# W_proj made ternary first, W_fc used straight from the ring of ternary tiles

### Which function is being tuned?

```python
def attn(x, W_q, W_kv, W_o):                    # x: 8 x 2048 x 2048, 16 heads of 128
    q, kv = (x @ W_q.T), (x @ W_kv.T)           # reshaped to heads
    qf, kvf = fft(q), fft(kv)                   # each divided by its l2 norm over the head
    kvf = cumsum(kvf, axis=1)
    return real(ifft(qf * kvf)) @ W_o.T

def ternary(w):                                 # groups of 64 along the rows
    s = clip(mean(abs(w_bf16), 64), 1e-8, None)
    return clip(round(w_bf16 / s), -1, 1) * s

def ffn(x, W_fc, W_proj):                       # W_fc 8192 x 2048, W_proj 2048 x 8192
    h = square(relu(x @ ternary(W_fc).T))
    return rms_norm(h) @ ternary(W_proj).T

x = x + layernorm(attn(layernorm(x), W_q, W_kv, W_o))
x = x + layernorm(ffn(layernorm(x), W_fc, W_proj))
```

### Which lines change?

W_proj's 64 tiles are made first, W_fc's after them. Attention has a slot in each step from the fourth on (60), the projection keeps 16, and the first product of group 0 has 56 slots; the second product has none. In group 0, TensorE reads 56 of the 64 W_fc tiles straight from the ring `tw` in the slot after they were made; the first 8 tiles, made during the projection, come through the chunk ring from DRAM and are spread among the others (`fc_order`). All tiles are still stored, since the later groups read them. A ring buffer is loaded again only when its tile was stored and, for those 56, used. The x3 loads of groups 1 and 2 both stand in the second product of group 0, two per chunk and then one per chunk. In group 0 the second product waits once for all 64 squares.

```diff
--- before.py
+++ after.py
@@ -49,16 +49,45 @@
 
 def a_slot(n):
 
-    return (n - 4) // 5 * 4 + (n - 4) % 5 if n >= 4 and (n - 4) % 5 != 4 else None
-
-
-def fc_slot(g, m):
-    return 64 + m // 4 * 3 + m % 4 if g == 0 and m % 4 != 3 else None
-
-
-def pj_slot(g, c):
-
-    return 112 + c if g == 0 and c < 19 else None
+    return n - 4 if n >= 4 else None
+
+
+NA = NSTEP - 4
+I0 = NA + NTT
+NPRE = I0 - 68
+LASTI = 131
+
+
+def fc_order(g):
+
+
+
+
+    if g:
+        return [(None, m, False) for m in range(NM)]
+    order, pre = [], 0
+    for i in range(I0, LASTI + 1):
+        order.append((i, i - 68, True))
+        if pre < NPRE and (i - I0) * NPRE >= pre * (NM - NPRE):
+            order.append((None, pre, False))
+            pre += 1
+    return order
+
+
+def fc_use(t):
+
+    for s, (i, m, direct) in enumerate(fc_order(0)):
+        if direct and m == t - 64:
+            return s + 1
+    return None
+
+
+def chunk_no(g, i):
+
+    n0 = NPRE // 2 + 32
+    if g:
+        return n0 + 64 * (g - 1) + i
+    return i if i < 32 else NPRE // 2 + i - 32
 
 
 def build_nc():
@@ -208,12 +237,11 @@
 
             return tile.rearrange("p (k q) -> p k q", q=P)
 
-        def chunk_used(e, n):
-
-            g, i = n // 64, n % 64
+        def chunk_used(e, g, i):
+
             d, kc = (i - 32) // 8, (i - 32) % 8
             if i < 32:
-                e.wait_ge(s_f, 80 * g + 2 * i + 2)
+                e.wait_ge(s_f, 80 * g + 1 + [m for _, m, _ in fc_order(g)].index(2 * i + 1))
             elif kc == 7:
                 e.wait_ge(s_f, 80 * g + 64 + 4 * d + 4)
             else:
@@ -342,7 +370,7 @@
                         h = pe.matmul(bk(BB[w % 7]), qvb[g % 2][:, o:o + P], wof[t][:, c * T:(c + 1) * T],
                                       start=(t == 0), stop=(t == NK - 1))
                     h.then_inc(s_b, 1)
-                tern_pair(48 + tt)
+                tern_pair(NA + tt)
 
 
             def ffn_bank(u):
@@ -353,26 +381,30 @@
                     pe.wait_ge(s_y, (58, 59, 60, 61, 62, 64)[u])
                 return bk(FB[u % 6])
 
-            def chunk_wait(n):
+            def chunk_wait(g, i):
+                n = chunk_no(g, i)
                 pe.wait_ge(s_ch[n % 4], NDMA * (n // 4 + 1))
                 return ring[n % 4]
 
             for g in range(NG):
                 x3 = x3T[g % 2]
                 pe.wait_ge(s_x3T[g % 2], NDMA * NK * (g // 2 + 1))
-                for m in range(NM):
-                    u, n = 80 * g + m, 64 * g + m // 2
-                    w = chunk_wait(n)
+                for s, (slot, m, direct) in enumerate(fc_order(g)):
+                    u = 80 * g + s
+                    tern_pair(slot)
+                    if direct:
+                        pe.wait_ge(s_tpr, 64 + m + 1)
+                        w = tw[(64 + m) % WRING]
+                    else:
+                        w = chunk_wait(g, m // 2)[:, m % 2 * 2048:(m % 2 + 1) * 2048]
                     b = ffn_bank(u)
                     for k in range(NK):
-                        o = m % 2 * 2048 + k * P
+                        o = k * P
                         h = pe.matmul(b, w[:, o:o + P], x3[:, k * T:(k + 1) * T], start=(k == 0), stop=(k == NK - 1))
                     h.then_inc(s_f, 1)
-                    tern_pair(fc_slot(g, m))
                 for d in range(4):
                     for kc in range(8):
-                        n = 64 * g + 32 + 8 * d + kc
-                        w = chunk_wait(n).rearrange("p (r k j) -> p r k j", r=4, j=P)
+                        w = chunk_wait(g, 32 + 8 * d + kc).rearrange("p (r k j) -> p r k j", r=4, j=P)
                         for tt in range(4):
                             u = 80 * g + 64 + 4 * d + tt
                             if kc == 0:
@@ -380,8 +412,8 @@
                             b = bk(FB[u % 6])
                             for k8 in range(8):
                                 k = 8 * kc + k8
-                                if tt == 0:
-                                    pe.wait_ge(s_h2, 64 * g + k + 1)
+                                if tt == 0 and (g or k == 0):
+                                    pe.wait_ge(s_h2, 64 * g + k + 1 if g else 64)
                                 o = k * T + tt * P
                                 h = pe.matmul(b, h2[:, o:o + P], w[:, :, k8, :], start=(k == 0), stop=(k == NM - 1))
                             if kc == 7:
@@ -401,13 +433,12 @@
                                                   start=(k == 0), stop=(k == NM - 1))
                                 if kc == 7:
                                     h.then_inc(s_gram, 1)
-                        tern_pair(pj_slot(g, 8 * d + kc))
 
 
         def vector_program(ve):
             def tern(i):
 
-                if i is None or i < 3:
+                if i is None or not 3 <= i < NTERN + 3:
                     return
                 t = i - 3
                 if t % 2 == 0:
@@ -539,7 +570,7 @@
                 if tt:
                     x2_make(tt - 1)
                 nmr(tt, ln2, mv2[tt % 2], r2[tt % 2], nm2[tt % 2])
-                tern(48 + tt)
+                tern(NA + tt)
                 if tt:
                     nmr(tt - 1, ln3, mv3[(tt - 1) % 2], r3[(tt - 1) % 2], nm3[(tt - 1) % 2])
             x2_make(15)
@@ -571,16 +602,14 @@
                 ln4_out(i)
 
             for g in range(NG):
-                for m in range(NM):
-                    f = 64 * g + m
-                    ve.wait_ge(s_fr, 80 * g + m + 1)
+                for s, (slot, m, _) in enumerate(fc_order(g)):
+                    f = 64 * g + s
+                    tern(slot)
+                    ve.wait_ge(s_fr, 80 * g + s + 1)
                     ve.tensor_tensor(h2[:, m * T:(m + 1) * T], rt[f % 3], rt[f % 3], op=ALU.mult).then_inc(s_h2, 1)
-                    tern(fc_slot(g, m))
                     if g and m % 8 == 7 and m < 32:
                         ln4(4 * (g - 1) + m // 8)
                 for d in range(4):
-                    for kc in range(8):
-                        tern(pj_slot(g, 8 * d + kc))
                     i = 4 * g + d
                     for tt in range(4):
                         u = 80 * g + 64 + 4 * d + tt
@@ -714,8 +743,8 @@
                 for c in range(4):
                     se.activation(yb[tt % 2][:, c * T:(c + 1) * T], bk(BB[(64 + 4 * tt + c) % 7]), AF.Identity,
                                   bias=nm2[tt % 2], scale=r2[tt % 2]).then_inc(s_y, 1)
-                tern_abs(48 + tt)
-                tern_sign(48 + tt)
+                tern_abs(NA + tt)
+                tern_sign(NA + tt)
                 if tt:
                     x3_make(tt - 1)
             x3_make(15)
@@ -735,23 +764,20 @@
                 se.activation(x2b[i % 2], x2b[i % 2], AF.Identity, bias=nm4[j]).then_inc(s_x2p, 1)
 
             for g in range(NG):
-                for m in range(NM):
-                    u, f = 80 * g + m, 64 * g + m
+                for s, (slot, m, _) in enumerate(fc_order(g)):
+                    u, f = 80 * g + s, 64 * g + s
+                    tern_abs(slot)
+                    tern_sign(slot)
                     se.wait_ge(s_f, u + 1)
                     if f >= 3:
                         se.wait_ge(s_h2, f - 2)
                     se.activation(rt[f % 3], bk(FB[u % 6]), AF.Relu).then_inc(s_fr, 1)
-                    tern_abs(fc_slot(g, m))
-                    tern_sign(fc_slot(g, m))
                     if g and m % 8 == 7 and m < 32:
                         ln4_rstd(4 * (g - 1) + m // 8)
                 if g == 0:
                     for i in range(2):
                         se.wait_ge(s_x2st[i], 8 * NDMA)
                 for d in range(4):
-                    for kc in range(8):
-                        tern_abs(pj_slot(g, 8 * d + kc))
-                        tern_sign(pj_slot(g, 8 * d + kc))
                     for tt in range(4):
                         u = 80 * g + 64 + 4 * d + tt
                         se.wait_ge(s_b4, 16 * g + 4 * d + tt + 1)
@@ -766,7 +792,9 @@
             def tern_load(t):
                 if t >= WRING:
                     tstored(gp, t - WRING)
-                gp.dma_start(out=tw[t % WRING], in_=(w1t[t] if t < 64 else w2t[t - 64])
+                    if fc_use(t - WRING):
+                        gp.wait_ge(s_f, fc_use(t - WRING))
+                gp.dma_start(out=tw[t % WRING], in_=(w2t[t] if t < 64 else w1t[t - 64])
                              ).then_inc(s_tl[t % WRING], NDMA)
 
             def tern_move(i):
@@ -776,7 +804,7 @@
                 t = i - 4
                 if 0 <= t < NTERN:
                     gp.wait_ge(s_tpr, t + 1)
-                    gp.dma_start(out=(w1s[t] if t < 64 else w2s[t - 64]), in_=tw[t % WRING]
+                    gp.dma_start(out=(w2s[t] if t < 64 else w1s[t - 64]), in_=tw[t % WRING]
                                  ).then_inc(s_tst[t % WRING], NDMA)
                 if WRING <= i + 1 < NTERN:
                     tern_load(i + 1)
```

(37 more changed lines are left out.)

### Where does the old version spend its time?

How to read it: one execution, slowest core, us unless ns; L and a number is a source line. 1 busy time by engine, 2 the same in 40 slices (tenths; PEclk the granted TensorE clock), 3 DMA queues, 4 the chain that set the end, 5 groups by cost and what they waited for, 6 DMA issues and landing times.

```text
span 3153.6 us, 39910 instructions; the slowest of 8 cores (3120.7 to 3153.6 us)
## 1 busy us (share of the span) xinstructions
PE 2781.9 (88%) x14336; PEld 1351.4 (43%) x14336; DVE 1129.2 (36%) x1616; ACT 1081.4 (34%) x1265; POOL 171.1 (5%) x316
## 2 busy tenths in 40 slices
PE   3699999988976666887879999999999999999994
PEld 2345454533432333444434444444444444444442
DVE  4567777764657344554330211000210000210001
ACT  4577677753546444564320221000221000220001
POOL 0001111110000011111000000000000000000000
PEclk9699999999998878898999999999999999999997
DMA  9266667665898999999994564544664444754442
GB/s 213 85 124 140 137 140 150 143 145 153 247 238 238 215 185 204 233 230 200 194 226 145 191 223 147 166 155 146 202 205 149 140 147 147 229 185 147 142 142 103
DMA packets 211869, 548.13 MB, mean 174 GB/s; under 512 B 45664, under 2 KB 62048, under 8 KB 201440
## 3 DMA queue, kind: packets, MB, share of 16 engines
q1 hardware_dynamic: 161376, 335.84, 36.6%
q0 software_dynamic: 48000, 192.96, 28.8%
q10 hardware_dynamic: 2304, 16.78, 1.6%
HBM read 511.97 MB, written 117.44 MB: 200 GB/s over the span
## 4 chain that ended last, share of the span: by engine, by line
PE 68%; DMA 15%; DVE 6%; ACT 5%; issue 4%; SPq 2%; ACTq 0%; DVEq 0%; POOL 0%; POOLq 0%
PE pall L386 25%; PE pall L369 22%; PE pall L290 14%; DMA arena<-w2t 5%; DMA w2s<-arena 4%; PE pall L242 2%; SPq L904 2%; ACT arena L609 2%; PE pall L400 2%; DMA arena<-qvs 1%; DVE small L527 1%; DVE arena L522 1%; ACT arena L715 1%; DMA arena<-w2s 1%; PE pall L342 1%
## 5 line engine op out<-in xcount | busy, mean ns | idle before, releaser
L386 PE MATMUL pall<-arena 128*128 128x512 bf16 x4096 | 913.5, 381 | 29.5 <-DMA arena<-w2s 17.2
L369 PE MATMUL pall<-arena 128*128 128x512 bf16 x4096 | 899.0, 382 | 33.9 <-DMA arena<-w1s 33.9
L369 PEld LDWEIGHTS pall<-arena 128*128 128x128 bf16 x4096 | 403.9, 99 | 520.6 <-issue 48.3
L386 PEld LDWEIGHTS pall<-arena 128*128 128x128 bf16 x4096 | 397.2, 98 | 487.7 <-issue 40.0
L290 PE MATMUL pall<-arena 128*128 128x512 bf16 x2048 | 491.6, 384 | 20.8 <-ACT arena L648 12.2
L577 DVE TENSOR_TENSOR arena<-arena 128x512 bf16<-128x512 bf16 x256 | 108.6, 425 | 717.6 <-ACT arena L743 717.0
L609 ACT ACTIVATE arena<-arena 128x2048 bf16<-128x2048 bf16 x128 | 245.1, 1914 | 303.9 <-DMA arena<-w2t 287.0
L743 ACT ACTIVATE arena<-pall 128x512 bf16<-128x512 f32 x256 | 150.6, 592 | 522.9 <-PE pall L369 522.9
L590 DVE BATCH_NORM_STATS2 small<-pall 128x6 f32<-128x512 f32 x64 | 44.6, 699 | 766.0 <-PE pall L386 765.9
L760 ACT CAST arena<-pall 128x512 bf16<-128x512 f32 x64 | 36.8, 586 | 792.1 <-DVE small L590 792.1
L290 PEld LDWEIGHTS pall<-arena 128*128 128x128 bf16 x2048 | 197.8, 99 | 243.1 <-issue 35.3
(11 more groups left out here) (56 smaller groups left out, 1398.1 us busy)
## 6 DMA issues: line engine op xcount, KB each, us to landing
arena<-w1s SPq DMA_DIRECT2D x128, 1024.0 KB, 5.8
arena<-w2s SPq DMA_DIRECT2D x128, 1024.0 KB, 6.0
arena<-w1t POOLq DMA_DIRECT2D x64, 512.0 KB, 8.0
w1s<-arena POOLq DMA_DIRECT2D x64, 512.0 KB, 4.4
arena<-w2t POOLq DMA_DIRECT2D x64, 512.0 KB, 12.2
w2s<-arena POOLq DMA_DIRECT2D x64, 512.0 KB, 12.1
arena<-xn ACTq DMA_DIRECT2D x16, 1024.0 KB, 9.7
arena<-xn SPq DMA_DIRECT2D x16, 1024.0 KB, 9.1
```

Of the source, the lines that this page charges most:

```text
L369: h = pe.matmul(b, w[:, o:o + P], x3[:, k * T:(k + 1) * T], start=(k == 0), stop=(k == NK - 1))
L386: h = pe.matmul(b, h2[:, o:o + P], w[:, :, k8, :], start=(k == 0), stop=(k == NM - 1))
```

### What were the times without the change?

| | |
|---|---|
| time, median of 3 runs | 3138.99 us (3138.62 to 3145.0) |
| profiled execution, its own time and span | 3155.18 us, span 3153.6 us (core 6) |
| cores, that execution | 3120.7 to 3153.6 us, granted clock 0.949 to 0.954 |
| PE, DVE, ACT, POOL busy | 88%, 36%, 34%, 5% |
| first product, all groups (L369) | 4096 matmuls, 899.0 us busy |
| second product, all groups (L386) | 4096 matmuls, 913.5 us busy |
| share of the chain that ended last: loads of W_proj tiles, stores of W_proj tiles | 5%, 4% |

### What happened to the run time?

Faster: a run takes 2.4% less time than it did.

The changed kernel takes 3066.37 us (lowest 3064.16) against 3141.99 us before; the ratio is 0.9756, interval 0.9734 to 0.9777. Its profiled execution has spans of 3032.4 to 3065.9 us and granted clocks of 0.964 to 0.970.

What follows compares the result with a forecast made beforehand. Making weights ternary was taken to pace group 0's feed-forward, then a ring-buffer loop its first product. First product -68, second -67, attention +10, start -5: about -130 us, so 3012 us, range 2972 to 3060.

Steps and rivals of the forecast that it cites:

- the mechanism that it gave for each of the two products: Group 0's feed-forward: most chunk loads leave the first product, a ring-buffer loop paces it; the second no longer waits for weights.
- the second product of group 0: Feed-forward of group 0: with no tiles made there, it falls from 305 to about 238 us, -67 us.
- the loop that paces the first product of group 0: Load, Abs and Sign, Relu and square, VectorE passes, matmuls: 5.5 to 6 us a slot, 335 us against 403.
- TensorE's work: First product of group 0: floor of 64 x 3.48 for matmuls and 56 x 0.9 for sums, about 273 us.
- what the DMA engines can move: First product of group 0: some 5.5 us of DMA work per tile, about the same pace as the loop.
- the prediction's turn: First product, four slots: load about 10, Abs and Sign 3.9, Relu and square 1.0, VectorE 3.7, matmuls 3.5; 22 to 24 us.
- 56 slots of ScalarE at 4.6 us: First product of group 0: ScalarE's floor, two passes of 1.91 and a Relu of 0.59 per slot, 275 us.
- The trigger: First product: a ring buffer comes free only when TensorE has used it, about one slot before Abs wants the next tile.
- The prediction's way to the other side: First product: TensorE waits a store and load every second slot, 9 us a slot, some 500 us; about 3,170 us; slower 0.04.
- TensorE's sums alone: Attention: 12 more tiles made there cost about 10 us on TensorE, busy over 0.9.
- The start: Start of group 0's feed-forward: gains 5 us, as the first tile needs no chunk.

### Why was the prediction wrong?

The prediction said 3012 us, range 2972 to 3060; the kernel took 3066. The direction was right, and so was the mechanism that it gave for each of the two products. Of a forecast gain of 130 us, 76 came.

**The main cause of the gain** is that the second product of group 0 no longer makes or awaits weights: from the start of that product to the last matmul of all it is 1670.8 us before and 1603.6 us after, 67.2 us, where the prediction had 67. Before, TensorE stood idle for 44.6 us in that product and spent 18.8 us on sums; after, it is never idle there. Moving 11 of its 19 tiles into attention, without any other part of the change, already gave 51.0 us of this.

**The step that failed most** is the loop that paces the first product of group 0. The prediction had a turn of 22 to 24 us for four slots, 5.5 to 6 us a slot, and so 335 us; the product took 364.9. That a loop through too few buffers sets the pace was right: with ten buffers in place of six, and loads issued four tiles further ahead, the same work takes 306.7 us and the kernel 3002.5 us, though loads land no sooner (8.2 us). So the pace of the changed kernel came neither from TensorE's work (forecast 273 us, busy 275 us with ten buffers) nor from what the DMA engines can move (share 0.77, and 0.95 with ten buffers).

Mis-sized was the turn. The trace shows two. The short one, load to load by way of Abs, Sign, Relu and VectorE, takes 17.7 us for three slots, 5.9 us a slot, which is what was forecast. The long one goes by way of the pair's sum and takes 28.7 us for four slots, 7.2 us a slot. It holds what the prediction's turn had left out: the sum, 3.57 us at half clock, some 3.5 us in which GpSimd issues a store and then holds the next load back, and in other turns the matmuls of a second, interspersed step (7.81 us for both). On average the slots took 6.5 us (364.9 / 56), and 12.3 us of the product are one wait for the first chunk, which the prediction had not counted there. It also took 403 us as the product's time before, that of the slowest core; the mean was 391. So the 42 us that are missing in the table are about 12 from this base, 12 from the chunk and 18 from the loop. A slip without effect: 56 slots of ScalarE at 4.6 us are 258 us, not 275.

**The trigger was half right.** The prediction had a buffer come free when TensorE has read it. In the trace GpSimd waits 3.4 us for that and 252.6 us for the tile's product, ahead of the store that it issues before each load. Putting the load ahead of the store is no way out: each load then waits for the landing of the store issued just before it, a slot takes 8.4 us and the kernel 3169.89 us. What the wait for the product costs where it stands is open; no run took the stores off GpSimd's queue. The prediction's way to the other side had 3170 us as well, at 9 us a slot, but by another wait, a store and a load every second slot; that the two times agree is chance.

**The first product gained by the chunk loads that left.** It is 26.4 us shorter with 8 more tiles. The 28 chunk loads that no longer run beside it are worth 36.0 us: put back, unread, they make it 400.9 us, with tile loads at 9.7 instead of 7.9 us and stores at 7.3 instead of 4.5.

**Attention was priced by TensorE's sums alone**, 10 us for 12 more tiles. It grew by 25.4, and by 25.6 in the kernel before with 60 slots in attention as the only change. The sums are 10.4 of these (12 x 0.87; 0.87 is half of the 1.74 us between the start of a pair's sum and the start of what follows it). On core 0 another 7.5 us are waits for the copy of a fold, 13 instead of 7 (16.3 against 8.8 us), and 4.4 us one wait for ScalarE that was not there before. The rest, some 3 us, is open. Taking most of Sign out of attention changed nothing, 698.1 against 697.5 us; so ScalarE's load is not the cause. Taking 49 us of sums off TensorE gave back 27.6 us, and ScalarE then waited 37.1 us for tile loads: attention is close to the limit of six buffers too. That the sums now miss the gaps where they had hidden the fold's copy was read in the timeline and not tested. Folding W_o grew by 3.2 us, unforeseen; it grew by 3.0 with the slots of attention as the only change, and why is open.

**The start** gained 15.4 us instead of 5, since the first tile needs no chunk; the wait of 12.3 us for the first chunk, one step later, took most of it back.

Sum of the misses: 42 in the first product, 15 in attention, 3 in the fold, less 10 at the start and 1 in the projection, 49 us by the mean of the cores. By the slowest core's time it is 54.

Loads here land in 8.2 us and stores in 4.6. The Trainium skill, "DMA: Bandwidth & Descriptors", section "Anatomy of one DMA — SWDGE (gpsimd) path", fits a transfer issued by GpSimd as 2.0 us plus its bytes over 436,000 per us, which for 512 KB is 3.2 us, an estimate. A tile load reads 1 MB of float32, for which the same fit gives 4.4 us, also an estimate. These traces differ, and the measured landings decide; the same loads took 11.5 and the stores 9.2 us with chunk loads beside them, so other traffic is one cause, and how much of the rest it explains no run here shows.

### What carries over to other kernels?

Where a ring of buffers goes through several engines, add up the whole loop, from load issue to load issue, by every path it can close on, with the waits and the half-clock matmuls in it. Divide each by the number of slots after which it closes (three and four here, with six buffers and each load issued one slot ahead), not by the number of buffers. If that is above the busiest engine's work per tile, buffers and not engines are what to add, until the next wait sets the pace; here it was the landing of stores. Before the order on an issuing queue is turned to remove a long wait, ask what each transfer will stand behind afterwards. Work that is spread more densely may fill the engine's time and still cost more than its own length: here 12 more tiles cost 25.4 us where their sums take 10.4.

### What did the runs show of the hardware?

A store of 512 KB issued by GpSimd ahead of a load landed in 4.6 us (median, DMA share 0.77); issued half a microsecond behind a load, in 7.1 us, while that load landed in 6.3, although the DMA engines were less busy (141 against 178 GB/s). With ten buffers stores stood half a microsecond behind loads as well and landed in 9.0 us, at a share of 0.95. DMA issues with the load put first, 1060:1500 of core 7, size and median us to landing:

```profile
w1s<-arena POOLq DMA_DIRECT2D x51, 512.0 KB, 7.1
arena<-w1t POOLq DMA_DIRECT2D x49, 512.0 KB, 6.3
```

The Trainium skill, "DMA: Bandwidth & Descriptors", section "SWDGE vs HWDGE vs iDMA", says that only one queue is allocated for transfers issued by GpSimd; the longer landing behind a load agrees with it, though no run here shows the queue itself.

With ten buffers, the granted clock of the first product was 0.98 in 1040:1345 on core 0, against 0.93 in 1040:1400 with six and 0.84 in 1040:1500 with the load ahead of the store. Shorter waits went with more clock: the pair's sum at 1292.86 us of the changed kernel's core 7, with TensorE at work until then, took 1.91 us at full clock (1.00); the one at 1306.24 us, after 4.16 us of idle time, took 3.57 us at half clock (0.50).
